# Direct maps through relu and summed over two groups ahead of their transposes

## What was changed

In layers 1 and 2 the direct maps are no longer transposed for both groups. The columns of a unit are laid out so that one group holds d 0 to 15 and the other d 16 to 31 of all eight samples (the writes to the scratch in DRAM, one for each half). Relu of the second group runs on ScalarE (`relu_far`), and VectorE takes the maximum with zero of the first group and adds the second (`sum_groups`). The one summed block of each 100 direct maps is transposed a step later than the hidden maps (`turn_directs`), and `directs` sums 16 values instead of 32. The bias must then be in ahead of the transposes: it stands as row 126 of the first K tile of the weights, against a row of ones in x. Layer 0 is turned as before. `DIRECT_AT` moves the direct sums of layers 1 and 2 by one step.

```diff
-DIRECT_AT = [[(9, 2), (10, 2), (11, 2), (12, 1), (13, 1)], [(7, 2), (8, 2), (9, 2), (10, 2)],
-             [(6, 3), (7, 3), (8, 3), (9, 3), (10, 4)]]
+DIRECT_AT = [[(9, 2), (10, 2), (11, 2), (12, 1), (13, 1)], [(8, 2), (9, 2), (10, 2), (11, 2)],
+             [(7, 4), (8, 4), (9, 4), (10, 4)]]
...
         self.k = K0 if layer == 0 else K1
+
+        self.kb = K0 if layer == 0 else KB
...
         def write_rows(eng, b, c, f0, top_row, written):
+
             n = min(GF, top_row - f0)
-            eng.dma_start(scratch[bass.ds(b * ROWS_E + f0, n), :].rearrange("f (s d) -> (f s) d", d=DIM),
-                          rows[0:n * BLOCK_B, c, :]).then_inc(written, 16)
+            first = scratch[bass.ds(b * ROWS_E + f0, 1), 0:1]
+            for g in range(GROUPS):
+                eng.dma_start(bass.AP(first.tensor, first.offset + g * P, [[COLS, n], [UC, COLS // UC], [DH, UNIT_B], [1, DH]]),
+                              rows[0:n * BLOCK_B, c, g * DH:(g + 1) * DH]).then_inc(written, 16)
...
         def load_w(eng, weights, c, room):
-            eng.dma_start(w_rooms[room], weights[:, c * CHUNK:(c + 1) * CHUNK, :]).then_inc(w_loaded[room], 16)
+            if c:
+                eng.dma_start(w_rooms[room], weights[:, c * CHUNK:(c + 1) * CHUNK, :]).then_inc(w_loaded[room], 16)
+                return
+
+            l = 1 if weights is w1 else 2
+            eng.dma_start(w_rooms[room][:, 1:CHUNK, :], weights[:, 1:CHUNK, :]).then_inc(w_loaded[room], 16)
+            eng.dma_start(w_rooms[room][0:K1, 0, :], weights[0:K1, 0, :]).then_inc(w_first[l - 1], 16)
+            for part in range(2):
+                eng.dma_start(w_rooms[room][K1:KB, 0, part * HALF:(part + 1) * HALF],
+                              bass.AP(bias.tensor, bias.offset + 2 * l + part, [[0, 1], [6, HALF]]),
+                              allow_slow_non_contiguous=True).then_inc(w_first[l - 1], 16)
...
+            def sum_groups(s):
+
+                d0 = HALF * (2 - s.layer)
+                dve.wait_ge(d_far[s.layer], s.unit + 1)
+                nc.vector.scalar_tensor_tensor(yraw[:, s.layer, 0, d0:MAPS], yraw[:, s.layer, 0, d0:MAPS], 0.0, yraw[:, s.layer, 1, d0:MAPS],
+                                               ALU.max, ALU.add).then_inc(d_summed[s.layer], 1)
...
                     multiply(line[p])
                     if p >= LAG:
                         low_part(line[p - LAG])
+                    if p >= LAG + 4 and line[p - LAG - 4].last and line[p - LAG - 4].layer:
+                        sum_groups(line[p - LAG - 4])
                     if p >= LAG + 3 and line[p - LAG - 3].last:
                         add_halves(line[p - LAG - 3])
...
             add_halves(TAIL[-1])
-
+            sum_groups(TAIL[-1])
+            dve.wait_ge(d_turned[2], UNITS)
             for part in range(2):
-                dve.wait_ge(y2_last, part + 1)
                 nc.vector.tensor_reduce(z[0:HALF, 2 + part, BATCH - UNIT_B:BATCH],
-                                        y_last[:, part, :].rearrange("p (s d) -> p s d", d=DIM),
+                                        ps[0:HALF, yt_bank(TAIL[-1].event_at), part * UC:part * UC + P].rearrange("p (s d) -> p s d", d=DH),
                                         mybir.AxisListType.X, ALU.add).then_inc(z_last, 1)
...
             def take_half(s):
                 b = acc_bank(s.layer, 0)
                 act.wait_ge(x_used, s.n + 1)
                 if not isinstance(s.unit, int) or s.unit:
-                    act.wait_ge(y_turned[s.layer], s.unit)
+                    if s.layer < 2:
+                        act.wait_ge(y_turned[s.layer], s.unit)
+                    if s.layer:
+                        act.wait_ge(d_turned[s.layer], s.unit)
                 nc.scalar.activation(yraw[:, s.layer, :, :], ps[:, b:b + GROUPS, MAPS:2 * MAPS], ACT.Copy).then_inc(y_half[s.layer], 1)
 
+            def relu_far(s):
+                d0 = HALF * (2 - s.layer)
+                act.wait_ge(y_summed[s.layer], s.unit + 1)
+                nc.scalar.activation(yraw[:, s.layer, 1, d0:MAPS], yraw[:, s.layer, 1, d0:MAPS], ACT.Relu,
+                                     bias=zeros).then_inc(d_far[s.layer], 1)
+
             def hidden(s):
+
                 l = s.layer
                 act.wait_ge(y_turned[l], s.unit + 1)
                 if not isinstance(s.unit, int) or s.unit:
                     act.wait_ge(h_loaded[l], s.unit * (16 * HG * len(SPREAD_H)))
                 nc.scalar.activation(h[l][0:HALF, :], ps[0:HALF, yt_bank(s.event_at), 0:UC], ACT.Relu,
-                                     bias=bias_sb[:, 2 * l:2 * l + 1]).then_inc(h_made[l], 1)
+                                     bias=bias_sb[:, 0:1] if l == 0 else zeros[0:HALF, :]).then_inc(h_made[l], 1)
 
             def directs(s, first, count):
                 l = s.layer
                 parts = (0, 1) if l == 2 else (1,)
                 total = len(parts) * UNIT_B
                 if first == 0:
-                    act.wait_ge(y_turned[l], s.unit + 1)
+                    act.wait_ge(y_turned[0] if l == 0 else d_turned[l], s.unit + 1)
                 for n in range(first, min(first + count, total)):
                     part, sample = parts[n // UNIT_B], n % UNIT_B
-                    at = part * UC + sample * DIM
-                    y = ps[0:HALF, yt_bank(s.event_at), at:at + DIM]
-                    ins = nc.scalar.activation(y, y, ACT.Relu, bias=bias_sb[:, 2 * l + part:2 * l + part + 1],
+                    y = ps[0:HALF, yt_bank(s.event_at), part * UC:(part + 1) * UC].rearrange("p (g s d) -> p g s d", g=GROUPS, d=DH)
+                    y = y[:, :, sample, :] if l == 0 else y[:, 0, sample, :]
+                    ins = nc.scalar.activation(y, y, ACT.Relu, bias=bias_sb[:, 1:2] if l == 0 else zeros[0:HALF, :],
                                                accum_out=z[0:HALF, l if l < 2 else 2 + part, bass.ds(s.unit * UNIT_B + sample, 1)])
                     if n == total - 1:
                         ins.then_inc(y_read, 1)
...
                     if o == 3 and s.at != N0 - 1:
                         take_half(s)
+                    if o == 5 and s.layer:
+                        relu_far(s)
                     if o == 6 and s.layer < 2 and s.at != N0 - 1:
                         hidden(s)
...
+            act.wait_ge(ones_made, 1)
+            act.dma_start(x[K1:KB, :, :, :].rearrange("p b t n -> p (b t n)").rearrange("p (r n) -> p r n", n=BATCH),
+                          g2b[0:1, :].unsqueeze(1).broadcast_to([1, XBUF * STEP_TILES * UC // BATCH, BATCH])).then_inc(ones_loaded, 16)
...
             take_half(TAIL[-1])
-            for part in range(2):
-                act.wait_ge(y_turned[2], UNITS)
-                nc.scalar.activation(y_last[:, part, :], ps[0:HALF, yt_bank(TAIL[-1].event_at), part * UC:(part + 1) * UC], ACT.Relu,
-                                     bias=bias_sb[:, 4 + part:5 + part]).then_inc(y2_last, 1)
+            relu_far(TAIL[-1])
...
+                    k = s.kb if s.first and a == 0 else s.k
                     for c in range(GROUPS):
-                        nc.tensor.matmul(ps[:, acc_bank(s.layer, c), 0:2 * MAPS], xh[0:s.k, buf_h, a, c * P:(c + 1) * P],
-                                         w[s.layer][0:s.k, t, :, :].rearrange("p h n -> p (h n)"),
+                        nc.tensor.matmul(ps[:, acc_bank(s.layer, c), 0:2 * MAPS], xh[0:k, buf_h, a, c * P:(c + 1) * P],
+                                         w[s.layer][0:k, t, :, :].rearrange("p h n -> p (h n)"),
                                          start=s.first and a == 0
...
                 pe.wait_ge(y_summed[s.layer], s.unit + 1)
                 if s.event_at >= 2:
                     pe.wait_ge(y_read, s.event - 1)
-                for part in range(2):
+                for part in range(2 if s.layer == 0 else 1):
                     for c in range(GROUPS):
                         at = part * UC + c * P
                         mm = nc.tensor.transpose(ps[0:HALF, yt_bank(s.event_at), at:at + P],
                                                  yraw[:, s.layer, c, part * HALF:(part + 1) * HALF], ident[:, :])
                 mm.then_inc(y_turned[s.layer], 1)
 
+            def turn_directs(s):
+                pe.wait_ge(d_summed[s.layer], s.unit + 1)
+                if s.layer == 1:
+
+                    pe.wait_ge(h_made[1], s.unit + 1)
+                elif s.event_at >= 2:
+                    pe.wait_ge(y_read, s.event - 1)
+                for part in range(2 - s.layer, 2):
+                    mm = nc.tensor.transpose(ps[0:HALF, yt_bank(s.event_at), part * UC:part * UC + P],
+                                             yraw[:, s.layer, 0, part * HALF:(part + 1) * HALF], ident[:, :])
+                mm.then_inc(d_turned[s.layer], 1)
+
+            def turned(line, p):
+
+                if line[p - 2].last and line[p - 2].layer < 2:
+                    turn_over(line[p - 2])
```

(62 more changed lines are left out.)

## The program it belongs to

```python
h = inputs                                      # (B, 40, 32)
for i, (W, bias) in enumerate(params):
    x = jnp.einsum('bhd,bmd->bhmd', h, inputs).reshape(B, -1, D)
    y = jax.nn.relu(jnp.einsum('oi,bid->bod', W, x) + bias[None, :, None])
    if i != n_layers - 1:
        h, direct = jnp.split(y, 2, axis=1)
    else:
        direct = y
    outs.append(direct)
result = jnp.concatenate(outs, axis=1)
return result.sum(-1)
...
z = _L0_rec_ref(e, ...)
h = jnp.concatenate([z, dense_ctx], axis=1)
h = jnp.maximum(h @ W_top1 + b_top1, 0.0)
h = jnp.maximum(h @ W_top2 + b_top2, 0.0)
y = h @ W_top3
```

## Where the time went without the edit

| | |
|---|---|
| time, median of 3 runs | 2834.91 us (2832.88 to 2837.69) |
| profiled execution, its own time | 2839.36 us |
| its span | 2837.4 us |
| TensorE matmul busy | 2788.4 us (98%), 19048 instructions |
| VectorE busy | 2727.0 us (96%), 2516 instructions |
| ScalarE busy | 1892.9 us (67%), 5570 instructions |
| GpSimd busy | 509.3 us (18%) |
| chain that ended last | TensorE 98%, VectorE 1% |
| granted TensorE clock, mean | 0.995 |

### One profiled run, no edit

The page is one execution under the profiler, slowest core; times in us unless marked ns, Lnnn a source line. Parts: engine busy times, 40 slices in busy tenths (PEclk is TensorE's granted clock), DMA queues, the critical chain, the costliest instruction groups (busy, mean ns, idle before and its releaser), DMA issues.

```text
span 2837.4 us, 64063 instructions
## 1 busy us (share of the span) xinstructions
PE 2788.4 (98%) x19048; PEld 2773.7 (98%) x19048; DVE 2727.0 (96%) x2516; ACT 1892.9 (67%) x5570; POOL 509.3 (18%) x457
## 2 busy tenths in 40 slices
PE   3999999999999999999999999999999999999999
PEld 3999999999999999999999999999999999999997
DVE  5999999999999999999999999999999999999994
ACT  3667666666667666666666676676666666676663
POOL 6876666676300000000000000000000000000000
PEclk9999999999999999999999999999999999999999
DMA  6333333333322323323322322322322223223220
GB/s 194 83 81 81 82 81 79 83 80 79 81 68 70 77 66 71 76 66 72 75 67 72 73 69 71 72 70 72 72 70 73 70 70 75 68 70 77 68 46 16
DMA packets 233706, 211.63 MB, mean 75 GB/s; under 512 B 35516, under 2 KB 230804, under 8 KB 233423
## 3 DMA queue, kind: packets, MB, share of 16 engines
q1 hardware_dynamic: 217809, 198.58, 28.8%
q0 software_dynamic: 13760, 7.81, 1.6%
q10 hardware_dynamic: 1962, 3.68, 0.4%
HBM read 140.47 MB, written 3.93 MB: 51 GB/s over the span
## 4 chain that ended last, share of the span: by engine, by line
PE 98%; DVE 1%; DMA 0%; issue 0%; ACT 0%; ACTq 0%; POOL 0%; SPq 0%; DVEq 0%; POOLq 0%
PE ps L669 59%; PE ps L676 35%; PE ps L688 3%; PE ps L717 1%; PE ps L727 0%; POOL rows L267 0%; DMA e_near_far<-scratch_e 0%; DVE x L424 0%; DMA scratch_e<-rows 0%; DVE xl L431 0%; ACTq L239 0%; DMA rows<-in_table,idx 0%; SPq L230 0%; ACT xh L516 0%; DVE yraw L438 0%
## 5 line engine op out<-in xcount | busy, mean ns | idle before, releaser
L669 PE MATMUL ps<-w,xh 125*128 125x400 f32 (+1 forms) x9088 | 1878.2, 348 | 39.0 <-ACT xh L516 38.9
L516 ACT ACTIVATE xh<-x 125x1024 fp32r<-125x1024 f32 (+2 forms) x1152 | 1207.9, 1049 | 715.7 <-PE ps L676 589.0
L669 PEld LDWEIGHTS ps<-w,xh 125*128 125x128 f32 (+1 forms) x9088 | 1582.8, 189 | 41.2 <-issue 41.1
L431 DVE TENSOR_TENSOR xl<-x,xh 125x1024 fp32r<-125x1024 f32 (+2 forms) x1152 | 1391.8, 1208 | 58.5 <-PE ps L676 49.5
L424 DVE TENSOR_TENSOR x<-hr,e_rep 125x1024 f32<-125x1024 f32 x1024 | 1249.5, 1221 | 2.5 <-DMA hr<-hr 2.5
L676 PEld LDWEIGHTS ps<-w,xl 125*128 125x128 f32 (+1 forms) x9088 | 1189.8, 191 | 2.4 <-DVE xl L431 2.2
L676 PE MATMUL ps<-w,xl 125*128 125x200 f32 (+1 forms) x9088 | 1185.4, 273 | 1.6 <-DVE xl L431 1.6
L553 ACT ACTIVATE ps<-ps,bias_sb 100x32 f32<-100x32 f32 x2032 | 504.5, 248 | 0.0
L553 ACT ACTIVATION_READ_ACCUMULATOR ps<-ps,bias_sb (+1 forms) x2032 | 401.9, 198 | 0.0
L267 POOL DMA_INDIRECT rows<-in_table,idx x160 | 280.4, 1752 | 67.7 <-issue 42.5
L533 ACT ACTIVATE yraw<-ps 128x400 f32<-128x400 f32 x192 | 97.1, 506 | 176.3 <-PE ps L676 176.3
(11 more groups left out here) (40 smaller groups left out, 64.3 us busy)
## 6 DMA issues: line engine op xcount, KB each, us to landing
e_rep<-scratch_e SPq DMA_DIRECT2D x512, 120.0 KB
e_near_far<-scratch_e SPq DMA_DIRECT2D x501, 120.0 KB
hr<-hr SPq DMA_DIRECT2D x508, 80.0 KB
hr<-hr SPq DMA_DIRECT2D x508, 45.0 KB
e_rep<-scratch_e SPq DMA_DIRECT2D x512, 5.0 KB
scratch_e<-rows POOLq DMA_DIRECT2D x217, 16.0 KB, 2.2
rows<-in_table,idx POOLq DMA_INDIRECT x160, 3.3
z<-in_w SPq DMA_DIRECT2D x4, 400.0 KB, 5.3
```

What stands on the lines that cost most here:

```text
L431: nc.vector.tensor_tensor(xl[0:s.k, s.at % LBUF, 0:s.tiles, :], x[0:s.k, s.at % XBUF, 0:s.tiles, :], xh[0:s.k, s.at % HBUF, 0:s.tiles, :]. ...
L516: nc.scalar.activation(xh[0:s.k, s.at % HBUF, 0:s.tiles, :], x[0:s.k, s.at % XBUF, 0:s.tiles, :], ACT.Copy).then_inc(xh_ready, 1)
L669: nc.tensor.matmul(ps[:, acc_bank(s.layer, c), 0:2 * MAPS], xh[0:s.k, buf_h, a, c * P:(c + 1) * P], w[s.layer][0:s.k, t, :, :].rearrange(" ...
```

## Forecast, written ahead of the run

The prediction took TensorE to bound the kernel, before and, by little, after. 2834.9 less 21 for transposes plus 1 for the start gave 2815 us, 8 times in 10 between 2806 and 2830; chance of faster 0.80.

## On the chip

The edit hardly moved the run time (-0.47%).

| | before | after |
|---|---|---|
| time, median | 2835.09 us (6 runs, 2832.88 to 2838.07) | 2822.30 us (6 runs, 2821.72 to 2822.62) |
| ratio, 95% interval | | 0.9953 (0.9940 to 0.9966) |
| profiled execution, its time and span | 2839.36, 2837.4 us | 2822.35, 2820.7 us |

The kernel became 12.8 us faster, 0.45%. The profiled execution of before was one of the longer ones (4.3 us above its median), so the spans differ by more than the medians.

What follows compares the result with a forecast made beforehand.

Steps and rivals of the forecast that it cites:

- Three transposes at 0.11 us each: TensorE's stream: nine transposes a unit instead of 12 save 0.33 us in each of 64 units, 21 us.
- VectorE was forecast to need 42.2 us a unit: VectorE's sums add 0.45 us a unit, making 42.2 us against TensorE's 42.5, so TensorE remains the bound, by little.
- the rival: VectorE's visible idle, about 0.6 us a unit, is all its slack: only about 10 us gained, 2825 us; no separate chance.
- The way to slower: VectorE's two sums a unit each wait some 0.5 us for ScalarE's relu: about 2857 us; chance of slower 0.10.
- The start: At the kernel's start, the doubled scratch writes cost perhaps 1 us, once.
- The bias row: On TensorE one tile becomes 126 rows deep instead of 125, no more columns pass; no cost counted.

## Looking back

### Why the prediction was right, and 7 us too low

The main cause of the outcome is that TensorE, which is busy without a gap from the fourth unit on (2670 of 2670 us from 120 to 2790 us), has nine transposes a unit instead of twelve. With three of them taken out of the kernel before and nothing else of the change made, the kernel took 2814.87 us against 2835.48, 20.6 us less, and a unit fell from 42.927 to 42.587 us. The change as a whole gained 12.8 us (2835.09 to 2822.30 us), because a longer start and a deeper K tile give back most of the rest.

- Three transposes at 0.11 us each were forecast to be worth 0.33 us a unit, 21 us in all. Measured alone: 0.340 us a unit and 20.6 us. This step held.
- VectorE was forecast to need 42.2 us a unit with the new sums, just under TensorE's 42.5, so that TensorE stays the bound. The sums took 0.18 and 0.28 us by the distance of the starts (forecast 0.17 and 0.27). With the sums taken out the unit stayed at 42.636 us. This step held, and the rival, that VectorE's visible idle of 0.6 us a unit is all its slack and the gain stops at 10 us, is ruled out. The slack was larger than the visible idle: the sums took 0.46 us of it and the shorter unit 0.29, and about 0.24 us a unit (2.5 us in 443) are still there. That the overlap of successive operations hid the difference is argued, not shown. One sum of this step does not come out: 32 operations at 1.13 us, 4.0 us of layer 0 and three halves at 0.48 make 41.6 us without the new sums, not 41.8. The margin only grows by it.
- The way to slower, sums that wait for ScalarE's relu, did not come about in the stream of units. Between 1599 and 1645 us neither sum waited. In the whole run they waited 7.9 us, 7.4 of them in one piece. Only after the last unit do relu and sum stand in the chain, for 0.9 us.
- The start was forecast to cost about 1 us for the doubled writes. This is the term that was mis-sized. With single writes and the bias row already in the weights the changed kernel took 2816.68 us instead of 2822.30: the two cost the start 5.6 us (6.6 us when each kernel is set against the kernel before measured beside it). The prediction gave no working for its 1 us. The trace shows nine issues of the doubled writes in a row, one every 0.65 us, ahead of the first full unit. The loads of the bias row were not counted at all: they make four issues and four transfers of the one load of each layer's first weights, and the chain waits 7.35 us for one of them. Single writes alone gave 0.6 us and the bias row in the weights alone 0.8 us, far less than both together. So each largely covers the other. By what is not shown: in the one profiled execution of each, other loads were slower and took the place (with single writes the load of the layer 0 weights took 9.20 us, with both edits 7.73; with the bias row in the weights the wait for layer 2's first weights took 7.22 us, with both edits 5.92).
- The bias row was put at nothing for TensorE, as no more columns pass. Contracting 125 rows instead of 126 in the first K tile of layers 1 and 2, on top of the two start edits, shortened the unit from 42.636 to 42.593 us, 2.6 us in 60 units. It is a small term, and one that was left out.

The sum from the measured terms: 20.6 us for the transposes, less 5.6 for the start, less 2.6 for the 126th row, leaves 12.4 us, and 12.8 were measured. That they agree so closely is partly luck: the runs of the kernel before spread over 5 us in the six beside the change and over 6.9 in the seven beside the run with the transposes alone, and the start term is 5.6 or 6.6 us by what it is set against. What scatters the runs was not settled.

### What to carry to other kernels

When one engine's instructions follow each other without a gap, count what is taken out of its stream by the distance of the starts, and check the engine that pays in the same way: busy durations overlap, and the visible idle was less than the real slack here. Count the start separately, with every issue and every wait that the change adds to it: a cost that is paid once ate more than a quarter of a gain earned in 64 units. Where taking off each of two suspects alone changes little, take off both before acquitting them.

### What the runs showed of the hardware

GpSimd's work stretched by far more than VectorE's load grew. Groups of GpSimd by shape, 200 to 900 us, the gather and the addition of the kernel before:

```profile
L267 POOL DMA_INDIRECT rows<-in_table,idx x126 | 190.3, 1510 | 53.6 <-issue 34.2 <-POOL idx L260 19.4
...
L260 POOL TENSOR_TENSOR idx<-ids_sb,base_sb 128x5 int32<-128x5 int32 x25 | 55.0, 2199 | 56.2 <-DMA scratch_e<-rows 56.2
```

The same of the kernel after, with the plain issues of the writes to the scratch:

```profile
L294 POOL DMA_INDIRECT rows<-in_table,idx x85 | 327.0, 3847 | 34.5 <-issue 20.7 <-POOL idx L287 13.8
L237 POOL DMA_DIRECT2D scratch_e<-rows x256 | 138.6, 541 | 63.2 <-DMA rows<-in_table,idx 41.1 <-issue 9.6
L287 POOL TENSOR_TENSOR idx<-ids_sb,base_sb 128x5 int32<-128x5 int32 x16 | 102.6, 6414 | 37.0 <-DMA scratch_e<-rows 37.0
```

In the kernel before the plain issues took 551 ns. They did not change; the gather and the five-element addition took 2.5 and 2.9 times as long. From 500 to 943 us VectorE was busy 436.26 us before and 440.24 after, so its free time fell from 6.7 to 2.8 us. But with the sums taken out it was busy 437.66 us, and the gather and the addition took 3031 and 11154 ns; with the transposes alone changed, at 438.04 us, they took 2700 and 11983. With single writes and the bias row in the weights VectorE was busy for the same 440.24 us as after the change, and they took 3816 and 11951. So both are longer in all runs in which VectorE has less free time than before, but VectorE's busy time alone does not set by how much, and the cause is not shown. It costs nothing here: GpSimd's busy time rose from 509.3 to 1070.5 us and it is done in the first half of the span.

The Trainium skill, page "SBUF — State Buffer", section "SBUF: two separate sides", says that VectorE and GpSimd share one pair of ports that is locked for a whole instruction, by a VectorE operation with two inputs in SBUF too, against a GpSimd operation that reads SBUF. The traces agree as far as they go (the addition, which reads SBUF, 2199 to 6414 ns, the plain issue 551 to 541). The lock itself no run here shows, nor why the addition took 6414 ns in one run and 11951 in another at the same VectorE time.

That one more row makes a unit longer was not expected either. The Trainium skill, page "TensorE: Matmul & The Clock Gate", section "LDWEIGHTS (loading the stationary operand)", says that the load of the stationary operand takes time by its columns and not by its rows. The loads of the trace agree nearly (for the high products a mean of 189 ns with 125 rows and 191 with 126, for the low products 191 with 125), and yet the unit grew by 0.043 us, about 11 ns for each of the four matmuls with 126 rows. Where in the stream these fall was not settled.
